# Moving the ScalarE fills behind both exponentials, starting the first step after twelve maxima, and rearranging the last attention step

**Profiler page.** The page is one execution under the profiler, slowest core; times in us unless marked ns, Lnnn a source line. Parts: engine busy times, 40 slices in busy tenths (PEclk is TensorE's granted clock), DMA queues, the critical chain, the costliest instruction groups (busy, mean ns, idle before and its releaser), DMA issues.

```text
span 402.2 us, 6740 instructions
## 1 busy us (share of the span) xinstructions
PE 386.5 (96%) x2378; PEld 221.6 (55%) x2378; DVE 261.8 (65%) x470; ACT 290.1 (72%) x402; POOL 292.9 (73%) x145
## 2 busy tenths in 40 slices
PE   8988899999999999999999999999999887999996
PEld 8754644554464446444544544454457434489995
DVE  6998677676867776766778687767773401664322
ACT  3665489778968886887889688968861897636763
POOL 3170099969899999989998999999897676900021
PEclk9999899999999999999999999999999999999999
DMA  4001010101222022112012420251034105000001
GB/s 141 8 0 53 0 55 0 54 3 52 57 53 54 4 53 54 54 41 66 2 55 55 133 75 4 55 157 56 22 69 125 53 1 155 4 2 15 13 28 52
DMA packets 28229, 19.45 MB, mean 48 GB/s; under 512 B 21249, under 2 KB 23681, under 8 KB 28197
## 3 DMA queue, kind: packets, MB, share of 16 engines
q1 hardware_dynamic: 27620, 18.05, 16.8%
q10 hardware_dynamic: 576, 0.98, 0.8%
HBM read 17.72 MB, written 1.17 MB: 47 GB/s over the span
## 4 chain that ended last, share of the span: by engine, by line
PE 75%; ACT 14%; issue 5%; DVE 4%; ACTq 0%; DVEq 0%
PE psum L649 22%; PE psum L638 20%; ACT probs L834 8%; PE psum L576 8%; PE psum L564 5%; PE psum L585 4%; PE psum L706 4%; PE psum L695 4%; PE psum L540 2%; ACT psum L903 2%; PE psum L660 1%; ACT attn_out L911 1%; PE psum L515 1%; DVE half_maxes L1062 1%; PE psum L601 1%
## 5 line engine op out<-in xcount | busy, mean ns | idle before, releaser
L1066 DVE TENSOR_REDUCE half_maxes<-psum 128x1 f32<-128x512 f32 x228 | 146.5, 684 | 38.1 <-PE psum L576 37.8
L834 ACT ACTIVATE probs<-psum 128x1024 f32<-128x1024 f32 x128 | 128.6, 1018 | 40.7 <-PE psum L638 39.6
L649 PE MATMUL psum<-probs,v_all 128*64 128x512 f32 x512 | 123.7, 604 | 0.0
L1282 POOL TENSOR_TENSOR sums<-sums,probs 128x1024 f32<-128x1024 f32 x31 | 74.2, 2393 | 2.6 <-ACT probs L834 2.5
L1282 POOL TENSOR_TENSOR odd_sum<-odd_sum,probs 128x1024 f32<-128x1024 f32 x31 | 74.4, 2399 | 0.0
L1282 POOL TENSOR_TENSOR sums<-probs 128x1024 f32<-128x1024 f32 x16 | 38.0, 2376 | 44.1 <-ACT probs L834 44.0
L649 PEld LDWEIGHTS psum<-probs,v_all 128*64 128x64 f32 x512 | 31.2, 136 | 62.2 <-issue 47.5
L1110 DVE TENSOR_SCALAR psum<-max_plane 128x512 f32<-128x512 f32 x46 | 32.0, 695 | 45.0 <-ACT probs L834 45.0
L638 PE MATMUL psum<-q_round,k_round 64*128 64x512 f32 x256 | 55.2, 426 | 5.3 <-ACT psum L903 2.0
L576 PE MATMUL psum<-k_round,q_round 64*128 64x512 f32 x256 | 56.5, 445 | 3.1 <-DVE half_maxes L1062 1.5
L903 ACT ACTIVATE psum<-max_plane 128x1024 f32<-128x1024 f32 x52 | 53.6, 1030 | 4.5
(11 more groups left out here) (123 smaller groups left out, 456.4 us busy)
## 6 DMA issues: line engine op xcount, KB each, us to landing
max_plane<-rows_scratch SPq DMA_DIRECT2D x16, 512.0 KB, 3.7
inv_sb<-inv_scratch SPq DMA_DIRECT2D x14, 256.0 KB, 3.9
max_rows_of<-maxes SPq DMA_DIRECT2D x128, 0.5 KB, 2.0
v_all<-in_fc SPq DMA_DIRECT2D x4, 512.0 KB, 5.7
fc_late<-in_fc SPq DMA_DIRECT2D x4, 512.0 KB, 5.8
out_h<-probs SPq DMA_DIRECT2D x8, 128.0 KB, 1.8
v_all<-in_w ACTq DMA_DIRECT2D x3, 256.0 KB, 3.6
woT<-in_wo SPq DMA_DIRECT2D x1, 256.0 KB, 3.5
```

Source lines behind the costliest of these rows:

```text
L649: last = pe.matmul(out_bank[head_rows(h), :], v_all[:, s, kc, head_rows(h)], probs[unit(s, kc, half) % TILES][:, h, :], start=(kc == 0), s ...
L834: last = act.activation(probs[u % TILES][:, heads, :], source, ACT.Exp, scale=SCALE)
L1066: dve.reduce_max(half_maxes[:, h, qc, keys:keys + 1], slot[:, h, :], AX.X).then_inc(maxed, 1)
L1282: pool.tensor_tensor(chain[:, :, :], first[:, :, :], probs[kc][:, :, :], ALU.add).then_inc(own, 1)
```

**Timings so far.**

| what | value |
|---|---|
| median of 3 executions | 402.34 us (402.18 to 472.35) |
| the profiled execution | 404.02 us, of which the span is 402.2 us |
| TensorE busy | 386.5 us (96%) |
| VectorE busy | 261.8 us (65%) |
| ScalarE busy | 290.1 us (72%) |
| GpSimd busy | 292.9 us (73%) |
| chain that ended last | PE 75%, ACT 14%, issue 5%, DVE 4% |

**Task.**

```python
h = relu(grouped_conv(emb_table[ids]))            # (2, 1024, 128), two taps
# attention on layernorm(h): 8 heads of 64
q, k, v = x @ Wq.T, x @ Wk.T, x @ Wv.T
attn = softmax(q @ k.T * 64 ** -0.5)              # over 1024 keys
h = h + (attn @ v) @ Wo.T + x                     # x = layernorm(h)
# expert FFN on layernorm(h): 8 experts, fixed token ranges of 128 per expert
xa = (normed * ln_g + ln_b) @ attn_w.T + attn_b + xf
y = gelu(xa @ fc1.T + fc1_b) @ fc2.T + fc2_b
h = h + gelu(y @ next_w.T + next_b)
```

**Modification.**

- The first step begins after 12 maxima and not 14; its first five parts hold 1, 2, 3, 3 and 3 maxima and not two each. The q and k projections of step 1 go from part 0 of step 0 to part 1.
- ScalarE's fills of the next part come after both exponentials of a part; before, the half fill stood between them.
- The first step has 10 unfilled units and not 4; the last step has 4 and not 8. Of all 128 units 96 are filled and not 98.
- In the last step VectorE does all fills, each whole, and ScalarE none.
- In the last step the output projection goes from banks 0 and 1 to ring banks, and behind the weighing in part 0. The norms are cut in five: the roots in part 1, half of normed2 in part 2 and in part 3, half of h1n in part 4 and in part 5. The item nt goes from part 3 to part 4, xa from part 5 to part 6.

```diff
-AHEAD = 14
+AHEAD = 12
-FFN_ITEMS = {(STEPS - 1, 0): [("wo",)], (STEPS - 1, 3): [("nt",)], (STEPS - 1, 5): [("xa",)], (STEPS - 1, 6): [("last den", 0)]}
+FFN_ITEMS = {(STEPS - 1, 4): [("nt",)], (STEPS - 1, 6): [("xa",), ("last den", 0)]}
+LAST_NORMS = {1: [("roots",)], 2: [("n2", 0)], 3: [("n2", 1)], 4: [("n1", 0)], 5: [("n1", 1)]}
 LATE_PLANES = [(s, kc, 0) for s in range(STEPS) for kc in (0, 1)]
-BEHIND_K, BEHIND_Q = [(s, 2, 0) for s in range(STEPS)], [(s, 3, 0) for s in range(STEPS)]
-UNFILLED = LATE_PLANES + BEHIND_Q + [(0, 2, 0), (STEPS - 1, 2, 0), (STEPS - 1, 4, 0), (STEPS - 1, 5, 0), (STEPS - 1, 0, 1), (STEPS - 1, 1, 1)]
+BEHIND_K = [(0, 4, 0)] + [(s, 2, 0) for s in range(1, STEPS - 1)]
+BEHIND_Q = [(0, 5, 0)] + [(s, 3, 0) for s in range(1, STEPS - 1)]
+FIRST_PLANES = [(0, kc, 0) for kc in (2, 3, 6)] + [(0, kc, 1) for kc in (0, 1, 2, 3)]
+UNFILLED = LATE_PLANES + BEHIND_Q + FIRST_PLANES + [(STEPS - 1, 4, 0), (STEPS - 1, 5, 0)]
 FILLED = [u for u in ALL_UNITS if u not in UNFILLED]
-HALVED = [u for u in FILLED if u[1] % 2 == 0 and u not in BEHIND_K]
+SCALAR_FILLED = [u for u in FILLED if u[0] < STEPS - 1]
+HALVED = [u for u in SCALAR_FILLED if u[1] % 2 == 0 and u not in BEHIND_K]
+VECTOR_FILLED = [u for u in FILLED if u in HALVED or u[0] == STEPS - 1]
...
-    if part == 0 and s + 1 < STEPS:
+    if part == (0 if s > 0 else 1) and s + 1 < STEPS:
         items += [("k", s + 1), ("q", s + 1)]
...
+FIRST_COUNTS = (1, 2, 3, 3, 3)
+def maxes_before(turn):
+    return AHEAD + sum(FIRST_COUNTS[:turn]) + 2 * max(0, turn - len(FIRST_COUNTS))
...
 def part_items(s, part):
-    maxes = [("max", *m) for m in MAXES[AHEAD + 2 * (s * PARTS + part):][:2]]
-    items = maxes[:1]
+    turn = s * PARTS + part
+    maxes = [("max", *m) for m in MAXES[maxes_before(turn):maxes_before(turn + 1)]]
     first, second = [("exp", *u) for u in units_of(s, part)]
     following = units_of(s, part + 1) if part + 1 < PARTS else []
-    items += [first] + [("share", *u) for u in following if u in HALVED] + [second] + maxes[1:]
-    beside = beside_values(s, part)
-    items += beside
-    items += [("fill", *u) for u in following if u in FILLED and u not in HALVED]
-    if s > 0 or part > 0:
-        items += [("pv", *u) for u in units_of(*divmod(s * PARTS + part - 1, PARTS))]
+    shares = [[("share", *u)] * (u in VECTOR_FILLED) for u in following] or [[], []]
+    if turn == 0:
+        items = [first, second] + maxes
+    elif len(maxes) == 3:
+        items = [maxes[0], first] + shares[0] + [maxes[1], second] + shares[1] + maxes[2:]
+    elif (s, part) == (STEPS - 1, 0):
+        items = maxes[:1] + [first, second] + maxes[1:] + shares[0] + shares[1]
+    else:
+        items = maxes[:1] + [first] + shares[0] + [second] + shares[1] + maxes[1:]
+    items += beside_values(s, part)
+    items += [("fill", *u) for u in following if u in SCALAR_FILLED]
+    if turn > 0:
+        items += [("pv", *u) for u in units_of(*divmod(turn - 1, PARTS))]
...
-    if s == STEPS - 1 and part in (1, 2, 3):
-        items.append(("norms", part))
+    if s == STEPS - 1:
+        items += [("wo",)] * (part == 0) + LAST_NORMS.get(part, [])
...
-        elif item[0] in ("k", "wo"):
+        elif item[0] == "k":
             pairs.append(EVEN_PAIR)
...
-                    if item[0] in ("fill", "share") and item[1:] in FILLED:
+                    if item[0] == "fill":
                         fill(item)
...
-            def fill_half(unit_item):
+            def vector_fill(unit_item):
...
-                dve.tensor_scalar(pair_view(PAIRS_OF[n])[:, 0, :], plane[:, 0, :], -1.0, None, ALU.mult).then_inc(half_filled, 1)
+                heads = slice(0, 1 if unit_item[1:] in HALVED else 2)
+                dve.tensor_scalar(to[:, heads, :], plane[:, heads, :], -1.0, None, ALU.mult).then_inc(vector_filled, 1)
```

More of the change, by code:

```diff
@@ L125, in step_items @@
     return items
-NO_SLOT = ("join", "hidden", "pv", "o", "inv", "norms", "fill", "share")
+NO_SLOT = ("join", "hidden", "pv", "o", "inv", "roots", "n1", "n2", "fill", "share")
 def numbered(items, first):
@@ L345, in build @@
         rows_loaded = sem("rows_loaded")
-        rows_stored, plane_loaded, filled_in, half_filled = (sem(n) for n in ("rows_stored", "plane_loaded", "filled_in", "half_filled"))
+        rows_stored, plane_loaded, scalar_filled, vector_filled = (sem(n) for n in ("rows_stored", "plane_loaded", "scalar_filled", "vector_filled"))
         summed = [[sem(f"summed_{p}_{half}") for half in ("low", "high")] for p in ("even", "odd")]
@@ L445, in max_rows @@
                 if i > 1:
-                    sp.wait_ge(filled_in, filled_up_to(i - 2, FILLED))
-                    sp.wait_ge(half_filled, filled_up_to(i - 2, HALVED))
+                    sp.wait_ge(scalar_filled, filled_up_to(i - 2, SCALAR_FILLED))
+                    sp.wait_ge(vector_filled, filled_up_to(i - 2, VECTOR_FILLED))
                 sp.dma_start(max_planes[half][:, :], rows_dram[half:half + 1].rearrange("a h n -> a (h n)").partition_broadcast(128)
@@ L736, in _ @@
                     if item[0] == "exp" and item[1:] in FILLED:
-                        pe.wait_ge(filled_in, FILLED.index(item[1:]) + 1)
-                        if item[1:] in HALVED:
-                            pe.wait_ge(half_filled, HALVED.index(item[1:]) + 1)
+                        if item[1:] in SCALAR_FILLED:
+                            pe.wait_ge(scalar_filled, SCALAR_FILLED.index(item[1:]) + 1)
+                        if item[1:] in VECTOR_FILLED:
+                            pe.wait_ge(vector_filled, VECTOR_FILLED.index(item[1:]) + 1)
                     else:
@@ L865, in ln_sqrt, with early_norms @@
                                bias=eps_squared[:, 0:1]).then_inc(ln_std, 1)
-            def early_norms(which, dst, done):
-                for j in range(KCH):
+            def early_norms(which, half, dst, done):
+                if (which, half) == (1, 0):
+                    act.wait_ge(shifted, 2)
+                for j in range(half * GROUP, (half + 1) * GROUP):
                     act.activation(dst[:, j, :], residual[:, j, :], ACT.Identity, bias=shift[:, which, j:j + 1],
@@ L900, in fill @@
                 if unit_item[1:] in HALVED:
-                    act.activation(to[:, 1, :], plane[:, 1, :], ACT.Copy, scale=-1.0).then_inc(filled_in, 1)
+                    act.activation(to[:, 1, :], plane[:, 1, :], ACT.Copy, scale=-1.0).then_inc(scalar_filled, 1)
                 else:
-                    act.activation(to, plane, ACT.Copy, scale=-1.0).then_inc(filled_in, 1)
+                    act.activation(to, plane, ACT.Copy, scale=-1.0).then_inc(scalar_filled, 1)
             def o_copy(s, half):
@@ L927, in _ @@
                         o_copy(item[1], item[2])
-                    elif item == ("norms", 1):
+                    elif item[0] == "roots":
                         ln_sqrt(0)
[L930 to L934, removed]
+                    elif item[0] == "n2":
+                        early_norms(1, item[1], normed2, n2_made)
+                    elif item[0] == "n1":
+                        early_norms(0, item[1], h1n, n1_made)
                     if n is not None:
@@ L1101, in join_last_pair @@
                 dve.tensor_tensor(last_pair[:, :, :], probs[KCH - 2][:, :, :], probs[KCH - 1][:, :, :], ALU.add).then_inc(joined, 1)
-            def fill_half(unit_item):
+            def vector_fill(unit_item):
                 _, s, kc, half = unit_item
                 n = ALL_ITEMS.index(("exp", s, kc, half))
-                plane = max_planes[half][:, :].rearrange("p (h n) -> p h n", h=2)
+                to, plane = pair_view(PAIRS_OF[n]), max_planes[half][:, :].rearrange("p (h n) -> p h n", h=2)
                 dve.wait_ge(*release(ALL_ITEMS[holders(n)[0][0]]))
                 dve.wait_ge(plane_loaded, 16 * (2 * s + half) + 16)
-                dve.tensor_scalar(pair_view(PAIRS_OF[n])[:, 0, :], plane[:, 0, :], -1.0, None, ALU.mult).then_inc(half_filled, 1)
+                heads = slice(0, 1 if unit_item[1:] in HALVED else 2)
+                dve.tensor_scalar(to[:, heads, :], plane[:, heads, :], -1.0, None, ALU.mult).then_inc(vector_filled, 1)
             def invert(s):
@@ L1155, in dve_step @@
                         invert(item[1])
-                    elif item[0] == "share" and item[1:] in HALVED:
-                        fill_half(item)
+                    elif item[0] == "share":
+                        vector_fill(item)
                     elif item[0] == "join":
                         join_last_pair()
-                    elif item == ("norms", 1):
+                    elif item[0] == "roots":
                         ln_inverse(0)
```

**Estimate beforehand.** TensorE was taken to bound the middle, busy 39.89 of 40 us, so only the two ends could gain: 4 + 1 + 0.9 = 5.9 us, 402.3 to 396.4 us, between 392.5 and 400.5 us.

**Effect.** Faster: a run takes 2.4% less time than it did.

| | before | after |
|---|---|---|
| median | 402.31 us (402.18 to 472.35, 4 executions) | 392.38 us (392.22 to 392.68, 4 executions) |
| ratio after to before | | 0.9755, 95% interval 0.9736 to 0.9774 |
| span of the profiled execution | 402.2 us | 390.4 us |
| TensorE / VectorE / ScalarE / GpSimd busy | 386.5 / 261.8 / 290.1 / 292.9 us | 379.4 / 270.1 / 273.3 / 293.1 us |
| chain that ended last | PE 75%, ACT 14% | PE 90%, ACT 2% |

The kernel is 9.9 us faster, 4 us beyond the forecast and just outside its range. The ratio leaves out one execution of the kernel before, of 472.35 us. The spans of the profiled executions differ by more, 11.8 us. The profiled one before (404.02 us) has a stretch of half clock at 41 us (granted clock 0.51 from 41 to 44 us) that its median execution (402.34 us) lacks; that is about 1.7 us of the difference.

A forecast was written before the change was run, and what follows sets the result against it.

The forecast's parts named there:

- Moving ScalarE's fills behind both exponentials frees nothing: Middle, 110 to 150 us: nothing expected, since ScalarE is busy 32.24 us of that window.
- The last step: At the end: 4 of the 5.6 us of TensorE's idle time saved, and 1.0 us from four units fewer.
- Taking the projection to other banks: Last step, 310 to 325 us: ring banks hide the scores' wait for VectorE's add, a 2.56 us TensorE gap.
- four units fewer with a fourth product: Last step: four units fewer need their fourth product, about 0.26 us a unit, 1.0 us in all.
- The first step: At the start: earlier scores and a better clock, less what is paid back, net gain 0.9 us.
- the two maxima put off: Start: two maxima fewer bring the first scores forward about 2.5 us; TensorE pays back 0.9 us later.
- six units more with a fourth product: First step: six more unfilled units cost 1.6 us.
- The 0.9 us that it added for the clock: Start, 40 to 60 us, granted clock 0.91: without the pause, perhaps half of 1.8 us lost returns, 0.9.
- The rival, by which VectorE's whole fills hold up each pair of scores in the last step by about 1 us: Last step: fills queue behind the projection's add and statistics; with first-part stalls too, 404 us; chance of slower 0.04.

The follow-up runs named there:

- the first four experiments: Beside the kernel before: ScalarE's order alone on it, 396.81 us; changed kernel without that order, 397.84 us; last step alone, 398.51 us; first step alone, 404.16 us.

**Why the prediction was too small.**

The forecast was 396.4 us, 5.9 us faster, with 0.78 against a gain of over 2%. The direction was right. The sum put one term at nothing, and that term is the main cause of the gain: the new order of ScalarE's fills gave 5.5 of the 9.9 us.

**"Moving ScalarE's fills behind both exponentials frees nothing" failed.** It was argued from the window from 110 to 150 us, where TensorE is busy 39.89 of 40 us and ScalarE 32.24. Put in alone, the new order took the kernel from 402.34 to 396.81 us and each middle step from 37.1 to 36.2 us; put back alone in the changed kernel, it took that from 392.38 to 397.84 us and the step to 37.1 again. The cause is completion waits on ScalarE, as adding two of them to the changed kernel showed: 396.37 us, 4.0 of the 5.5 us lost again. In the old order each fill followed the exponential whose banks it refills and had to wait until that had ended. The stretch from the start of a part's even exponential to the end of the odd fill took 3.83 us, and 3.37 us with the change. TensorE comes to the odd scores of the next part before 3.83 us are over: in three of the eight parts of a step it lost 0.26, 0.29 and 0.32 us, 0.9 us in all. With two waits the stretch was 3.75 us and the three losses 0.61 us, with one wait 3.60 and 0.20 us, so the loss follows the stretch.

**Why the busy share hid it.** TensorE's timeline of the kernel before shows such a wait (start us, us):

```profile
139.91 0.40 PE L638 MATMUL psum<-q_round,k_rest 64*128 64x512 f32 x2
140.31 0.50 PE L638 MATMUL psum<-q_round,k_round 64*128 64x512 f32 x2
140.64 0.40 PE L638 MATMUL psum<-q_rest,k_round 64*128 64x512 f32 x2
```

and its weight loads say who ended it:

```profile
140.31 0.19 PEld L638 LDWEIGHTS psum<-q_round,k_round 64*128 64x128 f32 x2 [0.44 <-ACT psum L903]
```

Undelayed pairs of products start 0.23 us apart in this part, but each is drawn 0.40 us long. The pair at 140.31 starts 0.40 us after the last one, and the next pair 0.33 us after it. So 0.27 us are lost and the row shows no idle time at all. The Trainium skill, "Perfetto Trace Analysis", section "Identifying the Most-Contended Engine", says that matmul busy time is no good measure of nearness to the limit, because the instructions are pipelined. The trace agrees: from 110 to 150 us, 39.89 us busy stood for 240 matmuls before, and 39.94 us for 246 after. The chain of waits gave a hint as well: in the middle of a step of the kernel before it runs over ScalarE, from 136.4 to 144.5 us, and ScalarE has 14% of the whole chain, against 2% after.

**The last step was sized well: 5 us forecast, 4 measured.** With only the last step changed the kernel took 398.51 us, and 397.82 at best. The split was not as thought. Taking the projection to other banks was to hide a wait of over 2 us, but alone it gave 1 us, at the same clock: behind it the norms, den and normT copies on ScalarE still held the pace. The rest came with the fills on VectorE, four units fewer with a fourth product, and the norms in five parts together; what each gives is not shown.

**The first step: 0.9 us forecast, nothing measured.** At the same clock the kernel with only the first step changed took 402.25 to 402.41 us, the kernel before 402.11 to 402.34. The scores did start 2.9 us earlier (37.48 against 40.37 us). By the forecast's own charges, 0.9 us for the two maxima put off and 1.6 us for six units more with a fourth product, 2.5 of the 2.9 us are taken back; no run measures these two apart. The 0.9 us that it added for the clock belongs to the profiled execution and not to the median one. In the profiled execution of the kernel before, the pairs of products from 41.6 to 43.4 us start 0.42 to 0.49 us apart, at half clock, and the span is 402.2 us; its executions with a mean granted clock of 1.0 have spans of 400.4 to 400.6 us.

**The rival, by which VectorE's whole fills hold up each pair of scores in the last step by about 1 us**, came about in part. In the changed kernel TensorE idles for them 1.15 us at one pair of units and 1.11 us at another, 2.2 us in all, and nowhere else. The last step is still 4 us shorter with them.

**What to carry to other kernels.**

On an engine that runs in order, put between an instruction and the one that needs its completion another that doesn't: here the same four ScalarE instructions took 0.46 us less a part. Where TensorE looks full, count its matmuls in a window, or measure a step by a landmark that comes once in each, before calling a change worthless there. An engine at 80% busy can still set the pace by the length of one stretch. Here taking a copy of 0.58 us a step from elsewhere in its queue brought nothing (402.72 us against 402.36), since the stretch kept its 3.83 us.

**What the hardware showed.**

- Two neighbouring exponentials of 1.02 us that do not wait for each other take 1.94 us in the changed kernel, so they overlap by 0.10 us; with a wait for completion between them they take 2.08 us. A fill that waits for the exponential right ahead starts 1.12 to 1.14 us after it; in the changed kernel, where nothing right ahead is waited for, two exponentials and the way to the fill take 1.82 us, 0.91 each. The Trainium skill, "ScalarE: Activation LUTs", section "What ACT_TABLE_LOAD costs", states an overlap of about 93 ns for neighbouring activations. The trace agrees with it, with 0.10 us. By these rows the price of a dependence is 0.14 us between two exponentials and about 0.2 us between an exponential and a fill.
- Executions of one kernel differ by stretches of granted clock at the lower of its two levels. Beside the first four experiments the kernel before ran at a mean of 0.996 in 6 of 13 executions (403.7 to 404.2 us) and at 0.999 or 1.0 in the others (402.1 to 402.3 us). In its profiled execution the stretch follows the idle time ahead of the first scores. In that of the kernel with only the first step changed it lies in the last step (granted clock 0.83 from 330 to 340 us), where the row of the clock in 40 slices has the 8:

```profile
PEclk9999999999999999999999999999999998999999
```

- The changed kernel, and the changed kernel with the half fill put back between the exponentials, ran at a mean of 0.999 or 1.0 in all 4 executions of each. Both have the pause at the start and the pause in the last step shortened; that this is the cause is only argued.
